# A message-passing kernel: TensorE's hundred units as a loop of four, picks from a ring that ScalarE fills, and a mark ring of four instead of five

## The chip, the cores and the metric

One Trainium2 chip, one of its cores. The metric is the device time of one execution in microseconds (us); lower is better. Before the change it is 11497.05 us, the median of three runs (11487.84 to 11501.35).

## What is computed

The graph has 12,500 nodes with 32 features and 200,000 edges, sorted by destination. Cut to what matters here:

```python
def grad(h):                                  # the sum over edges, in all twelve layers
    return segment_sum(h[src] * edge_weight[:, None], dst, N)

h = relu(layernorm(x))
for W, b in lift:                             # 8 layers
    g = l2_normalize(grad(h))
    h = l2_normalize(concatenate([h, g], 1) @ W + b)
for W, b in proj:                             # 4 layers
    h = tanh(concatenate([h, grad(h)], 1) @ W + b)
x = x + h
x = x + convolution(relu(layernorm(x)))       # per edge: a radial net mixes features and harmonics, then a sum by dst
```

## The kernel before, in words

The program has three stages. First (to about 2950 us) the edges are sorted into slots by pairs of node blocks, and for each group of slots two matrices of ones and zeros, the marks, are made and stored to memory. Then come the twelve layers (to about 7960 us), and last the convolution. The change is in the layers alone, apart from the size of the ring in which the marks are made.

**Tiling.** A node is a lane of one of 100 blocks. There are 20 source groups of 5 blocks (STEPS) and 5 chunks of 20 destination blocks (CHUNKS). A unit is one source group with one chunk, so a layer has 100 units (UNITS), chunk by chunk. A unit has 20 tiles of 128 slots (UNIT_TILES). Edges that find no slot are "spilled" and are added at the end of the layer from rows that POOL gathers with indirect DMAs (lines 751 and 760), paced by the units that are done.

**The features in three parts.** At the start of a layer VectorE splits `h` into three bf16 parts whose sum is `h` (`parts`, lines 1234 to 1237), and signals `parts_ready`. Products of bf16 parts with marks then add up to fp32 accuracy.

**A unit on the engines.** SyncE loads the unit's marks, the pick half and the place half, 320 KB each (`load_marks`, line 645), into slot q % RING of `mark_ring`; RING is 5. The load of a unit waits until the adds of the unit five before are done (`unit_added`, line 642). TensorE picks: 60 matmuls (`gather`, line 1811), with `parts` as weights and the pick marks as the moving operand, into two PSUM banks. ScalarE copies both banks into `picked` (line 1548). TensorE transposes five tiles (`turn_slots`, line 1826), so that slots are lanes. VectorE multiplies by the edge weights and splits the products into three parts, six operations (`weigh_unit`, lines 1144 to 1154). TensorE adds: 20 matmuls (`add_unit`, line 1843) with the place marks as weights, into `unit_sums`, which stay in four PSUM banks for a chunk. At the end of a chunk VectorE sums the parts of `unit_sums` into `hg` (`join_chunk`, line 1161), and TensorE clears the banks with four matmuls of zeros (`clear_unit_sums`, line 1834), which waits for `chunk_joined`.

**What sets the order.** Each engine has one stream, written out by hand, with waits on semaphores. TensorE's is in `add_chunk`: wait for the next unit's picks, transpose this unit, pick the next one, and add the one before. All 100 units of a layer stand in the stream one after another; only the loop over the layers (line 1865) turns back. At a chunk's end the last unit is added right behind the one before it. VectorE and ScalarE go through the 20 units of a chunk in a loop over chunks. SyncE's stream of `load_marks` is in the order of the units, two DMAs for each.

After the units TensorE waits for the last join, clears seven banks (line 1877), adds the spilled edges (line 1888), then makes the layer's dense part (lines 1899 and 1915); VectorE adds the spilled sums at line 1204. The loops of the convolution on TensorE turn back at line 1966.

Of the kernel before, what the change touches and what calls it, by code (L numbers as in the profile page):

```python
# [24 lines left out]
def build_gnn(nc, x, src, dst, edge_attr, edge_weight, lift_W, lift_b, proj_W, proj_b, w1, b1, w2, b2, out):  # L25
# [6 lines left out]
    F32, I32, BF16, FP8 = mybir.dt.float32, mybir.dt.int32, mybir.dt.bfloat16, mybir.dt.float8e4  # L32
    ALU = mybir.AluOpType
    ACT = mybir.ActivationFunctionType
    AX = mybir.AxisListType.X

    N, D = x.shape
    E = src.shape[0]
    LANES = 128
# [13 lines left out]
    CAP, SRC_PER_TILE = 25, 5  # L53
    SLOTS = CAP * SRC_PER_TILE
    STEPS = BLOCKS // SRC_PER_TILE
    CHUNKS, COLS_OF = 5, 5
# [37 lines left out]
    assert SRC_CHUNKS == 16  # L94

    UNIT_COLS = UNIT_TILES * LANES
    RING = 5
    assert STEPS % RING == 0 and UNITS % 2 == 0
    PICK_BANKS = ((0, 3), (3, 5))
    PICK_COLS = COLS_OF * CAP  # L100
# [63 lines left out]
    with ctx:  # L164
# [3 lines left out]
        def sem(name):  # L168
            return ctx.enter_context(nc.semaphore(name))
# [142 lines left out]
        ring_flat = space[:, carve.at - RING * 2 * UNIT_COLS // 4:carve.at]  # L312
        mark_ring = ring_flat.bitcast(FP8).rearrange("p (r k c) -> p r k c", r=RING, k=2)
        source_ring = ring_flat[:, 0:UNIT_COLS].bitcast(BF16).rearrange("p (s c) -> p s c", s=2)
        messages_at = carve.at
        message_words = carve(2 * UNIT_TILES * PARTS * D)
        message_parts = message_words.rearrange("p (k t c d) -> p k t c d", k=2, c=PARTS, d=D)
# [158 lines left out]
        table_stored = sem("table_stored")  # L476
        h_ready = sem("h_ready")
        parts_ready = sem("parts_ready")
        picks_loaded = [sem(f"picks_loaded{i}") for i in range(RING)]
        places_loaded = [sem(f"places_loaded{i}") for i in range(RING)]  # L480
        pair_gathered = sem("pair_gathered")
# [1005 lines left out]
        def _(act):  # L1487
# [48 lines left out]
            for lift, first, layers in ((True, 0, LIFTS), (False, LIFTS, PROJS)):  # L1536
                with act.Fori(first, first + layers, 1) as layer:
                    act.wait_ge(h_ready, layer + 1)
                    a.activation(hg[:, :, 0:D], h, ACT.Copy).then_inc(h_copied, 1)
                    with act.Fori(0, CHUNKS, 1) as j:  # L1540
                        for q in range(STEPS):
                            n = layer * UNITS + j * STEPS + q
                            if q != 1:
                                act.wait_ge(slots_turned, n + 1 - (1 if q == 0 else 2) + 1)
                            to = picked[:, q % 2, :, 0:SLOTS].rearrange("p c (k r) -> p k c r", k=SRC_PER_TILE)
                            for bank, (s0, s1) in enumerate(PICK_BANKS):
                                act.wait_ge(pair_gathered, 2 * n + bank + 1)
                                a.activation(to[:, s0:s1, :, :],  # L1548
                                             pair_picked[:, bank, 0:(s1 - s0) * PICK_COLS].rearrange(
                                                 "p (k c r) -> p k c r", k=s1 - s0, r=CAP), ACT.Copy  # L1550
                                             ).then_inc(pair_copied, 1)
                    if lift:
                        act.wait_ge(sums_joined, layer + 1)
                        a.activation(work, hg[:, :, D:2 * D], ACT.Square).then_inc(sums_squared, 1)
                        act.wait_ge(norm_floored, 2 * layer + 1)
                        a.activation(stat[:, :], stat[:, :], ACT.Sqrt).then_inc(norm_ready, 1)
                    for k in range(GROUPS):
                        act.wait_ge(turned_ready, layer * GROUPS + k + 1)
                        a.activation(hgT[:, k % 2, :], turned[:, k % 2, :], ACT.Copy).then_inc(turned_copied, 1)
                    act.wait_ge(biased, layer * OUTS + OUTS)  # L1560
                    if lift:
                        a.activation(h, work, ACT.Square).then_inc(sums_squared, 1)
                        act.wait_ge(norm_floored, 2 * layer + 2)
                        a.activation(stat[:, :], stat[:, :], ACT.Sqrt).then_inc(norm_ready, 1)
                    else:
                        a.activation(h, work, ACT.Tanh).then_inc(h_ready, 1)
# [139 lines left out]
        def _(pe):  # L1706
# [95 lines left out]
            pe.wait_ge(half_offsets_ready, 16)  # L1802
            pe.wait_ge(params_loaded, 16 * (6 + 6))

            def gather(layer, n, q):
                cells = mark_ring[:, q % RING, 0, :].rearrange("p (c g l) -> p c g l", g=LANE_GROUPS, l=LANES)
                for bank, (s0, s1) in enumerate(PICK_BANKS):
                    for s in range(s0, s1):
                        for c in range(PARTS):
                            for g in range(LANE_GROUPS):  # L1810
                                last = mm(pair_picked[D * g:D * (g + 1), bank, (s - s0) * PICK_COLS:(s - s0 + 1) * PICK_COLS],  # L1811
                                          parts[:, q * SRC_PER_TILE + s, c, :], cells[:, :, g, CAP * s:CAP * (s + 1)],
                                          start=c == 0, stop=c == PARTS - 1)
                    last.then_inc(pair_gathered, 1)

            def loads_of(layer, j, q):
                return (layer * CHUNKS + j) * (STEPS // RING) + q // RING + 1

            def await_picks(layer, j, q):
                pe.wait_ge(picks_loaded[q % RING], 16 * loads_of(layer, j, q))  # L1820

            def turn_slots(n, q):
                pe.wait_ge(pair_copied, 2 * n + 2)
# [10 lines left out]
                    mm(unit_sums[:, k, 0:SUMS_PER_BANK * PARTS * D], zeros_bf[:, 0:LANES],  # L1834
                       zeros_bf[:, 0:SUMS_PER_BANK * PARTS * D], start=True, stop=True)

            def add_unit(layer, j, n, q):
                pe.wait_ge(bf_ready, 2)
                pe.wait_ge(places_loaded[q % RING], 16 * loads_of(layer, j, q))
                pe.wait_ge(least_split, 2 * n + 2)  # L1840
                for t in range(UNIT_TILES):
                    to = (t % SUMS_PER_BANK) * PARTS * D
                    last = mm(unit_sums[:, t // SUMS_PER_BANK, to:to + PARTS * D],  # L1843
# [2 lines left out]
                              start=False, stop=True, skip_group_check=True)  # L1846
                last.then_inc(unit_added, 1)

            def add_chunk(layer, j, more):
                first = (layer * CHUNKS + j) * STEPS  # L1850
                for q in range(STEPS):
                    if q + 1 < STEPS or more:
                        await_picks(layer, j + (q + 1) // STEPS, (q + 1) % STEPS)
                    turn_slots(first + q, q)
                    if q + 1 < STEPS:
                        gather(layer, first + q + 1, q + 1)
                    elif more:
                        gather(layer, first + STEPS, 0)
                    if q == 1:
                        clear_unit_sums(layer * CHUNKS + j)  # L1860
                    if q:
                        add_unit(layer, j, first + q - 1, q - 1)
                add_unit(layer, j, first + STEPS - 1, STEPS - 1)

            with pe.Fori(0, LAYERS, 1) as layer:
                pe.wait_ge(parts_ready, layer + 1)
                await_picks(layer, 0, 0)
                mm(slots_of_unit[:, 0, :], zeros_bf[:, 0:LANES], zeros_bf[:, 0:D], start=True, stop=True)
                gather(layer, layer * UNITS, 0)
                for j in range(CHUNKS):  # L1870
                    add_chunk(layer, j, j + 1 < CHUNKS)

                turns = pe.value_load(spill_turns[0:1, 0:1], min_val=1, max_val=MAX_SPILL_TURNS)
                base = pe.value_load(spill_bases[0:1, bass.ds(layer, 1)], min_val=0, max_val=LAYERS * MAX_SPILL_TURNS)
# [167 lines left out]
```

## Time and profile before

| | |
|---|---|
| median of three runs | 11497.05 us |
| profiled execution | 11491.44 us |
| its span | 11489.8 us |
| instructions | 341,188 |
| granted TensorE clock, mean of the span | 0.795 of full speed |
| read from and written to memory | 1050.89 MB and 140.94 MB |

The span is from the first instruction to the last of one profiled execution; the execution's own time is 1.6 us longer. PE is TensorE's matmul, PEld its weight load, DVE is VectorE, ACT is ScalarE, POOL is GpSimd and SP is SyncE; PEldq and SPq are the sequencers of those engines. An instruction is named by its engine and the line of the kernel that issues it. "Idle before" is the time in which the engine stood still just before a group's instructions, with what ended it; "issue" stands there where no semaphore that the profile knows did.

### The profile page before, as it was taken

The page shows a single profiled execution, that of the slowest core. Times are in us where ns is not written, and L with a number is a line of the kernel's source. Part 1 is how long each engine was busy: PE and PEld are TensorE (multiplying, and loading weights), DVE is VectorE, ACT ScalarE, POOL GpSimd, SP SyncE. Part 2 cuts the span into 40 slices and gives each one's busy share as a digit, 9 for nine tenths or more (in the row PEclk, how much of TensorE's full clock was granted, in tenths as well). Part 3 has the DMA queues.
Part 4 walks back from the last instruction along what each step waited for, and adds up shares of the span by engine and source line. Part 5 has one row for each costly group of instructions (what it writes and reads, how often), then busy time and mean ns, then how long its engine had stood idle before and what let it go on. Part 6 is the DMA issues. An engine that isn't in the chain of part 4 may idle for free.

```text
span 11489.8 us, 341188 instructions
## 1 busy us (share of the span) xinstructions
PE 7439.1 (65%) x130026; PEld 4989.4 (43%) x130039; DVE 9304.2 (81%) x19089; ACT 3129.3 (27%) x7671; POOL 5310.8 (46%) x5027
## 2 busy tenths in 40 slices
PE   2555555300578777777777777876777777777773
PEld 2444444200566666666666666765222222222221
DVE  8777777547878777777777777877999999999995
ACT  0111111038322222222222222222444444444441
POOL 3777777500212311311311311222877777777772
PEclk9999999975889888888988988987555555555555
DMA  4111111148746546646645655753222222222221
GB/s 172 26 26 26 26 26 25 26 170 286 213 146 192 165 146 178 172 145 172 178 147 164 183 162 155 209 161 111 37 36 34 36 36 36 36 36 36 36 33 19
DMA packets 717935, 1211.35 MB, mean 105 GB/s; under 512 B 186448, under 2 KB 334067, under 8 KB 713635
## 3 DMA queue, kind: packets, MB, share of 16 engines
q1 hardware_dynamic: 434084, 1058.42, 29.4%
q0 software_dynamic: 146832, 69.31, 5.9%
q10 hardware_dynamic: 136012, 67.95, 2.5%
q8 instruction: 907, 14.86, 0.5%
q14 instruction: 100, 0.82, 0.0%
HBM read 1050.89 MB, written 140.94 MB: 104 GB/s over the span
## 4 chain that ended last, share of the span: by engine, by line
PE 30%; DVE 26%; issue 17%; DMA 3%; POOL 2%; DVEq 1%; ACT 1%; SPq 0%; POOLq 0%; ACTq 0%
PE psum L1843 10%; PE psum L1811 10%; PE psum L1826 6%; DVE space L1365 3%; DVE space L1398 2%; DVE space L1399 2%; DMA space<-src_rows 2%; DVE space L1361 2%; DVE space L1333 2%; PE psum L1888 2%; PE psum L1915 2%; DVE space L1410 2%; DVE space L1403 2%; DVE space L1343 2%; POOL space L778 1%
## 5 line engine op out<-in xcount | busy, mean ns | idle before, releaser
L778 POOL DMA_INDIRECT space<-feature_table,space x2000 | 2462.6, 1231 | 615.1 <-issue 614.8
L705 POOL TENSOR_TENSOR claim_out<-claim_in 128x1 f32<-128x1 f32 x443 | 99.3, 224 | 4706.3 <-DMA table<-space 2670.6
L1931 PE MATMUL psum<-w_mix,space 64*128 64x448 f32 x4144 | 1838.8, 984 | 0.0
L1548 ACT ACTIVATE space<-psum 128x375 f32<-128x375 f32 x2400 | 951.7, 435 | 2973.1 <-PE psum L1811 2925.7
L714 POOL DMA_INDIRECT slots<-space x1568 | 1506.4, 961 | 466.1 <-issue 412.2
L1144 DVE TENSOR_TENSOR space<-psum,space 128x320 f32<-128x320 f32 x2400 | 1066.0, 485 | 786.8 <-PE psum L1826 767.7
L1811 PE MATMUL psum<-space 128*32 128x125 fp8e4 x72000 | 1342.4, 224 | 278.7 <-issue 276.2
L1843 PE MATMUL psum<-space 128*128 128x96 bf16 x24000 | 1295.8, 208 | 204.9 <-issue 150.5
L1811 PEld LDWEIGHTS psum<-space 128*32 128x32 bf16 x72000 | 1080.3, 98 | 533.7 <-issue 528.2
L1843 PEld LDWEIGHTS psum<-space 128*128 128x128 fp8e4 x24000 | 1109.2, 97 | 359.0 <-issue 238.0
L760 POOL DMA_INDIRECT space<-table,space x864 | 1090.3, 1262 | 281.8 <-issue 281.8
L1154 DVE TENSOR_TENSOR space<-space 128x320 f32<-128x320 f32 x2400 | 1066.1, 485 | 0.0
L1150 DVE TENSOR_TENSOR space<-space 128x320 f32<-128x320 f32 x2400 | 1060.2, 483 | 0.0
L1826 PE MATMUL psum<-identity,space 128*128 128x128 f32 x6000 | 907.2, 283 | 80.1 <-ACT space L1548 42.7
L1751 PE MATMUL psum<-space 128*128 128x100 bf16 x1568 | 295.3, 278 | 824.9 <-DVE space L948 689.8
L1583 ACT ACTIVATE space<-space,b_col,w_col 128x256 f32<-128x256 f32 x518 | 310.2, 600 | 1637.8 <-PE psum L1931 1628.7
L1361 DVE TENSOR_TENSOR space<-psum,space 128x512 f32<-128x512 f32 x1036 | 704.6, 680 | 32.0 <-PE psum L1931 21.3
L1599 ACT ACTIVATE space<-columns,space 128x128 bf16<-128x128 f32 x2072 | 655.4, 387 | 185.6 <-issue 175.6
L1826 PEld LDWEIGHTS psum<-identity,space 128*128 128x128 f32 x6000 | 654.7, 143 | 107.5 <-ACT space L1548 57.0
L1928 PE MATMUL psum<-space,ones_bf 3*128 3x448 bf16 x2072 | 553.5, 531 | 209.3 <-DVE space L1365 135.5
L1951 PE MATMUL psum<-space 128*128 128x32 bf16 x6000 | 198.9, 186 | 729.9 <-DVE space L1417 729.9
L1931 PEld LDWEIGHTS psum<-w_mix,space 64*128 64x128 f32 x4144 | 502.2, 295 | 378.7 <-issue 378.7
(291 smaller groups left out, 11507.8 us busy)
## 6 DMA issues: line engine op xcount, KB each, us to landing
space<-marks SPq DMA_DIRECT2D x2400, 320.0 KB
space<-src_rows SPq DMA_DIRECT2D x102, 640.0 KB, 4.7
marks<-space SPq DMA_DIRECT2D x100, 640.0 KB, 3.2
space<-distances ACTq DMA_DIRECT2D x200, 320.0 KB
space<-block_ids SPq DMA_DIRECT2D x198, 200.0 KB
slots<-space SPq DMA_DIRECT2D x83, 448.0 KB, 9.3
space<-feature_table,space POOLq DMA_INDIRECT x2072, 2.7
slots<-space POOLq DMA_INDIRECT x1608, 2.1
```

The source lines that it names most:

```text
L714: g.indirect_dma_start(out=slots, out_offset=bass.IndirectOffsetOnAxis(ap=stage_row[:, s, c:c + 1], axis=0), in_=stage[:, s, c, :], in_off ...
L760: g.indirect_dma_start(out=spill_rows[0:GATHERED, t, :], out_offset=None, in_=table, in_offset=bass.IndirectOffsetOnAxis(ap=spill_rec[0:GA ...
L778: g.indirect_dma_start(out=gathered_rows[0:SLOTS, half, t, :], out_offset=None, in_=feature_table, in_offset=bass.IndirectOffsetOnAxis(ap= ...
L1144: v.tensor_tensor(row[:, half, :], slots_of_unit[:, half, :], slot_w[:, bass.ds(at * UNIT_TILES + k * HALF_TILES, HALF_TILES)].rearrange(" ...
L1150: v.tensor_tensor(left[:, half, :], row[:, half, :], tops[0][:, half, :], ALU.subtract).then_inc(left_split, 1)
L1154: v.tensor_tensor(least[:, half, :], left[:, half, :], tops[1][:, half, :], ALU.subtract).then_inc(least_split, 1)
L1361: v.tensor_tensor(prod_s[:, at, :, :], radial[:, bank, 0:MIX_S].rearrange("p t (u j) -> p t u j", j=2 * U), z[:, :, 0:2, :].rearrange("p t ...
L1548: a.activation(to[:, s0:s1, :, :], pair_picked[:, bank, 0:(s1 - s0) * PICK_COLS].rearrange("p (k c r) -> p k c r", k=s1 - s0, r=CAP), ACT.Copy
L1811: last = mm(pair_picked[D * g:D * (g + 1), bank, (s - s0) * PICK_COLS:(s - s0 + 1) * PICK_COLS], parts[:, q * SRC_PER_TILE + s, c, :], cel ...
L1826: last = nc.tensor.transpose(slots_of_unit[:, c * LANE_GROUPS:(c + 1) * LANE_GROUPS, :].rearrange("p t d -> p (t d)"), picked[:, q % 2, c, ...
L1843: last = mm(unit_sums[:, t // SUMS_PER_BANK, to:to + PARTS * D], mark_ring[:, q % RING, 1, t * LANES:(t + 1) * LANES], message_halves[:, q ...
L1931: last = mm(radial[:, 2 * ring + odd, 0:MIX_S + MIX_V], hidden[odd * HIDDEN:(odd + 1) * HIDDEN, slot, upper * LANES:(upper + 1) * LANES], ...
```

## The change

The ring of marks shrinks from five slots to four. In the freed room lies `staged`, a ring of four slots of 480 bf16 elements (5 blocks x 3 parts x 32). ScalarE fills it: three slots at the start of a layer, behind a wait for `parts_ready`, then after its copies for unit q the slot for unit q + 3, one more instruction per unit. TensorE's picks read their weights from `staged` instead of `parts`, and wait for `parts_staged` besides the marks. TensorE's stream no longer has 100 units written out: `unit_step` picks unit k + 2, adds unit k, waits for the marks of unit k + 3 and transposes unit k + 2; four such steps are the body of a loop that is turned five times for each chunk, with a loop over four chunks around it; the last chunk has a loop of its own of four turns, and its last four units are written out. The clearing of the sums stands at the beginning of each chunk, ahead of the step. Each `add_unit` begins with one more matmul, of zeros, onto one column of the sums. The load of a unit's marks waits for the adds of the unit four before it.

```diff
--- before.py
+++ after.py
@@ -94,7 +94,9 @@
     assert SRC_CHUNKS == 16
 
     UNIT_COLS = UNIT_TILES * LANES
-    RING = 5
+    RING = 4
+    STAGED_AHEAD = RING - 1
+    STAGED_OF_LAYER = UNITS + STAGED_AHEAD
     assert STEPS % RING == 0 and UNITS % 2 == 0
     PICK_BANKS = ((0, 3), (3, 5))
     PICK_COLS = COLS_OF * CAP
@@ -312,6 +314,8 @@
         ring_flat = space[:, carve.at - RING * 2 * UNIT_COLS // 4:carve.at]
         mark_ring = ring_flat.bitcast(FP8).rearrange("p (r k c) -> p r k c", r=RING, k=2)
         source_ring = ring_flat[:, 0:UNIT_COLS].bitcast(BF16).rearrange("p (s c) -> p s c", s=2)
+        staged = carve(RING, SRC_PER_TILE * PARTS * D // 2).bitcast(BF16)
+        carve.at += 2 * UNIT_COLS // 4 - RING * SRC_PER_TILE * PARTS * D // 2
         messages_at = carve.at
         message_words = carve(2 * UNIT_TILES * PARTS * D)
         message_parts = message_words.rearrange("p (k t c d) -> p k t c d", k=2, c=PARTS, d=D)
@@ -476,6 +480,7 @@
         table_stored = sem("table_stored")
         h_ready = sem("h_ready")
         parts_ready = sem("parts_ready")
+        parts_staged = sem("parts_staged")
         picks_loaded = [sem(f"picks_loaded{i}") for i in range(RING)]
         places_loaded = [sem(f"places_loaded{i}") for i in range(RING)]
         pair_gathered = sem("pair_gathered")
@@ -1537,6 +1542,16 @@
                 with act.Fori(first, first + layers, 1) as layer:
                     act.wait_ge(h_ready, layer + 1)
                     a.activation(hg[:, :, 0:D], h, ACT.Copy).then_inc(h_copied, 1)
+
+                    def stage_parts(q):
+                        at = (q % STEPS) * SRC_PER_TILE
+                        a.activation(staged[:, q % RING, :],
+                                     parts[:, at:at + SRC_PER_TILE, :, :].rearrange("p b c d -> p (b c d)"),
+                                     ACT.Copy).then_inc(parts_staged, 1)
+
+                    act.wait_ge(parts_ready, layer + 1)
+                    for q in range(STAGED_AHEAD):
+                        stage_parts(q)
                     with act.Fori(0, CHUNKS, 1) as j:
                         for q in range(STEPS):
                             n = layer * UNITS + j * STEPS + q
@@ -1549,6 +1564,7 @@
                                              pair_picked[:, bank, 0:(s1 - s0) * PICK_COLS].rearrange(
                                                  "p (k c r) -> p k c r", k=s1 - s0, r=CAP), ACT.Copy
                                              ).then_inc(pair_copied, 1)
+                            stage_parts(q + STAGED_AHEAD)
                     if lift:
                         act.wait_ge(sums_joined, layer + 1)
                         a.activation(work, hg[:, :, D:2 * D], ACT.Square).then_inc(sums_squared, 1)
@@ -1802,22 +1818,20 @@
             pe.wait_ge(half_offsets_ready, 16)
             pe.wait_ge(params_loaded, 16 * (6 + 6))
 
-            def gather(layer, n, q):
+            def gather(q):
                 cells = mark_ring[:, q % RING, 0, :].rearrange("p (c g l) -> p c g l", g=LANE_GROUPS, l=LANES)
                 for bank, (s0, s1) in enumerate(PICK_BANKS):
                     for s in range(s0, s1):
                         for c in range(PARTS):
                             for g in range(LANE_GROUPS):
                                 last = mm(pair_picked[D * g:D * (g + 1), bank, (s - s0) * PICK_COLS:(s - s0 + 1) * PICK_COLS],
-                                          parts[:, q * SRC_PER_TILE + s, c, :], cells[:, :, g, CAP * s:CAP * (s + 1)],
+                                          staged[:, q % RING, (s * PARTS + c) * D:(s * PARTS + c + 1) * D], cells[:, :, g, CAP * s:CAP * (s + 1)],
                                           start=c == 0, stop=c == PARTS - 1)
                     last.then_inc(pair_gathered, 1)
 
-            def loads_of(layer, j, q):
-                return (layer * CHUNKS + j) * (STEPS // RING) + q // RING + 1
-
-            def await_picks(layer, j, q):
-                pe.wait_ge(picks_loaded[q % RING], 16 * loads_of(layer, j, q))
+            def await_picks(layer, rounds, q):
+                pe.wait_ge(parts_staged, layer * STAGED_OF_LAYER + rounds * RING + q + 1)
+                pe.wait_ge(picks_loaded[q % RING], 16 * (layer * (UNITS // RING) + rounds + q // RING + 1))
 
             def turn_slots(n, q):
                 pe.wait_ge(pair_copied, 2 * n + 2)
@@ -1834,10 +1848,11 @@
                     mm(unit_sums[:, k, 0:SUMS_PER_BANK * PARTS * D], zeros_bf[:, 0:LANES],
                        zeros_bf[:, 0:SUMS_PER_BANK * PARTS * D], start=True, stop=True)
 
-            def add_unit(layer, j, n, q):
-                pe.wait_ge(bf_ready, 2)
-                pe.wait_ge(places_loaded[q % RING], 16 * loads_of(layer, j, q))
-                pe.wait_ge(least_split, 2 * n + 2)
+            def add_unit(layer, rounds, q):
+                pe.wait_ge(places_loaded[q % RING], 16 * (layer * (UNITS // RING) + rounds + 1))
+                pe.wait_ge(least_split, 2 * (layer * UNITS + rounds * RING + q) + 2)
+                mm(unit_sums[:, 0, 0:1], zeros_bf[:, 0:LANES], zeros_bf[:, 0:1], start=False, stop=True,
+                   skip_group_check=True)
                 for t in range(UNIT_TILES):
                     to = (t % SUMS_PER_BANK) * PARTS * D
                     last = mm(unit_sums[:, t // SUMS_PER_BANK, to:to + PARTS * D],
@@ -1846,29 +1861,38 @@
                               start=False, stop=True, skip_group_check=True)
                 last.then_inc(unit_added, 1)
 
-            def add_chunk(layer, j, more):
-                first = (layer * CHUNKS + j) * STEPS
-                for q in range(STEPS):
-                    if q + 1 < STEPS or more:
-                        await_picks(layer, j + (q + 1) // STEPS, (q + 1) % STEPS)
-                    turn_slots(first + q, q)
-                    if q + 1 < STEPS:
-                        gather(layer, first + q + 1, q + 1)
-                    elif more:
-                        gather(layer, first + STEPS, 0)
-                    if q == 1:
-                        clear_unit_sums(layer * CHUNKS + j)
-                    if q:
-                        add_unit(layer, j, first + q - 1, q - 1)
-                add_unit(layer, j, first + STEPS - 1, STEPS - 1)
+
+            def unit_step(layer, rounds, k):
+                gather(k + 2)
+                add_unit(layer, rounds, k)
+                await_picks(layer, rounds, k + 3)
+                turn_slots(layer * UNITS + rounds * RING + k + 2, k + 2)
 
             with pe.Fori(0, LAYERS, 1) as layer:
-                pe.wait_ge(parts_ready, layer + 1)
                 await_picks(layer, 0, 0)
                 mm(slots_of_unit[:, 0, :], zeros_bf[:, 0:LANES], zeros_bf[:, 0:D], start=True, stop=True)
-                gather(layer, layer * UNITS, 0)
-                for j in range(CHUNKS):
-                    add_chunk(layer, j, j + 1 < CHUNKS)
+                gather(0)
+                await_picks(layer, 0, 1)
+                turn_slots(layer * UNITS, 0)
+                gather(1)
+                await_picks(layer, 0, 2)
+                turn_slots(layer * UNITS + 1, 1)
+                with pe.Fori(0, CHUNKS - 1, 1) as j:
+                    clear_unit_sums(layer * CHUNKS + j)
+                    with pe.Fori(0, STEPS // RING, 1) as m:
+                        for k in range(RING):
+                            unit_step(layer, j * (STEPS // RING) + m, k)
+                clear_unit_sums(layer * CHUNKS + CHUNKS - 1)
+                with pe.Fori(0, STEPS // RING - 1, 1) as m:
+                    for k in range(RING):
+                        unit_step(layer, m + (CHUNKS - 1) * (STEPS // RING), k)
+                last = UNITS // RING - 1
+                unit_step(layer, last, 0)
+                gather(3)
+                add_unit(layer, last, 1)
+                turn_slots(layer * UNITS + UNITS - 1, 3)
+                add_unit(layer, last, 2)
+                add_unit(layer, last, 3)
 
                 turns = pe.value_load(spill_turns[0:1, 0:1], min_val=1, max_val=MAX_SPILL_TURNS)
                 base = pe.value_load(spill_bases[0:1, bass.ds(layer, 1)], min_val=0, max_val=LAYERS * MAX_SPILL_TURNS)
```

## Rows read from the trace of the kernel before

**Rows 1.** The page's first part: busy time, share of the span, instructions.

```profile
PE 7439.1 (65%) x130026; PEld 4989.4 (43%) x130039; DVE 9304.2 (81%) x19089; ACT 3129.3 (27%) x7671; POOL 5310.8 (46%) x5027
```

**Rows 2.** Chain of waits, first and last layer: start us, us, what.

```profile
2952.71 3.64 DVE space L1237
...
3319.65 3.50 DVE space L1204
...
7570.95 3.64 DVE space L1237
...
7930.66 3.50 DVE space L1204
```

**Rows 3.** Lines 1811, 1843, layer 12: durations ns, first and last start.

```profile
L1811 PE MATMUL psum<-space x6000: 217/220/310, 7574.9 to 7888.1; 128*32 128x125 fp8e4 x194
...
L1843 PE MATMUL psum<-space x2000: 202/205/279, 7582.9 to 7893.6; 128*128 128x96 bf16 x182
```

**Rows 4.** Timeline of layer 2: start us, us, engine, line, [idle before].

```profile
3394.17 0.73 PE L1826 MATMUL psum<-identity,space 128*128 128x128 f32 x5
...
3394.83 0.86 PEld L1811 LDWEIGHTS psum<-space 128*32 128x32 bf16 x60 [0.17 <-issue]
...
3396.68 0.73 PE L1826 MATMUL psum<-identity,space 128*128 128x128 f32 x5
```

**Rows 5.** Windows: PE, PEld, DVE, ACT, POOL busy us; clock, DMA share, GB/s.

```profile
2960.00:3320.00 360.00, 290.06 (x8895) 248.73 (x8894) 289.26 (x659) 78.72 (x198) 90.72 (x78) 0.94 0.66 189
...
3394.40:3396.90 2.50, 2.50 (x87) 2.23 (x86) 2.49 (x7) 0.76 (x2) 1.02 (x1) 1.00 0.94 283
...
8800.00:8864.10 64.10, 50.02 (x240) 15.75 (x240) 63.01 (x116) 26.28 (x67) 49.89 (x43) 0.50 0.21 36
```

**Rows 6.** The timeline at a chunk's end.

```profile
3450.56 0.98 PE L1834 MATMUL psum<-zeros 128*128 128x480 bf16 x4 [1.56 <-DVE space L1161]
```

**Rows 7.** Groups by line, all layers: busy us, mean ns | idle before.

```profile
L1843 PEld LDWEIGHTS psum<-space 128*128 128x128 fp8e4 x24000 | 1109.2, 97 | 359.0 <-issue 238.0
...
L1811 PEld LDWEIGHTS psum<-space 128*32 128x32 bf16 x71940 | 1078.8, 98 | 533.6 <-issue 528.2
...
L1826 PEld LDWEIGHTS psum<-identity,space 128*128 128x128 f32 x5995 | 653.8, 143 | 106.8 <-ACT space L1548 56.2 <-issue 46.6
L1548 ACT ACTIVATE space<-psum 128x375 f32<-128x375 f32 x1199 | 585.9, 489 | 2739.7 <-PE psum L1811 2702.5 <-issue 30.9 <-PE psum L1826 6.4
```

**Rows 8.** The page's DMA queues, whole span: packets, MB, share of 16 engines.

```profile
q8 instruction: 907, 14.86, 0.5%
```

**Rows 9.** Queues and DMA issues, layers alone (last number: us to landing).

```profile
q8 instruction: 897, 14.70, 1.2%
...
space<-slots POOLq DMA_DIRECT2D x11, 504.0 KB, 4.6
```

**Rows 10.** Branches of two TensorE loops: ns min/median/max, first and last.

```profile
L1865 PEldq COMPARE_BRANCH  x12: 73/3586/3856, 3359.8 to 7956.7; - x12
...
L1966 PEldq COMPARE_BRANCH  x40: 76/208/248, 8079.3 to 10585.2; - x40
```

**Rows 11.** Chain of waits where marks held up the transposes.

```profile
3602.62 0.41 PE psum L1843 x5
...
3603.19 7.34 DMA space<-marks
3610.53 0.24 issue
```

**Rows 12.** SyncE's timeline: a pair of mark loads.

```profile
3583.90 0.85 SPq L645 DMA_DIRECT2D space<-marks  x2
```

**Rows 13.** Windows from that issue on, columns as in rows 5.

```profile
3583.90:3585.50 1.60, 1.35 (x64) 1.18 (x63) 0.80 (x3) 0.08 (x1) 0.00 (x0) 1.00 0.36 50
3585.50:3587.10 1.60, 1.60 (x41) 1.40 (x29) 1.60 (x6) 0.68 (x2) 0.00 (x0) 1.00 0.93 358
```

**Rows 14.** What line 1826 waited for in the layers: us, times.

```profile
  DMA space<-marks: 4.9, 4
```

## The prediction

> **What bounds the kernel now.** I began with the page: TensorE is busy 65% and VectorE 81% of the span [rows 1]. The profiled execution took 11491.44 us, 5.6 us under the median of the three runs, 11497.05; sums are made against it. The change touches only the twelve message-passing layers, so I cut those out next. In the chain of waits the unit work of a layer begins after the last of VectorE's splits (line 1237) and ends ahead of the join at line 1204; from the end of the one to the start of the other the first layer takes 363.3 us and the last 356.1, and the mean of the twelve is 361.8 [rows 2]. In layer 12 the first pick matmul starts at 7574.9 and the last add matmul at 7893.6 [rows 3], 318.9 us with its own length; 37.2 of the 356.1 are therefore spills and clearing. So a layer's 100 units take **325 us in the mean**, 3900 of 11490.
>
> An undisturbed stretch of the timeline shows what a unit costs: its transposes start at 3394.17, the next unit's at 3396.68 [rows 4]. The period is 2.50 us, and TensorE and VectorE are each busy for all of such a window (2.50 and 2.49) [rows 5]: both bound it. So 100 units should take 250 us. The start of a layer adds some 6.5 (pipe to fill, slow clock), and I put each of the four chunk ends at 4.5: the adds of a chunk's last unit are not hidden behind a pick, and the clearing waits for VectorE's join (1.56 us in the one shown) [rows 6]. That makes 274. The other 50 us are in the groups by line: the weight loads at lines 1811, 1843 and 1826 followed 528, 238 and 47 us of idleness marked "issue" [rows 7]. Of that, 0.17 us a unit is the ordinary step after the transposes [rows 4], 204 us; the remaining 609 are 51 us a layer. No semaphore explains them, but the queue of kind "instruction" does: 907 packets of 16 KB in the program [rows 8], 897 of them in the layers [rows 9], 75 a layer. TensorE's stream is 100 units written out, 17,000 matmuls and weight loads, read from memory in every layer, and at 170 in 2.5 us it outruns its packets.
>
> **Step 1: the loop of four.** Its body is 4 x (60 + 20 + 5 + 1) = 344 matmuls and as many weight loads. Does a turn back reload them? Two rows bound that: the branch of the layer loop, whose body is all 100 units, took 3.586 us in the median, the branch of the convolution's loop 0.208 [rows 10]. That one has 240 matmuls and 240 loads in a turn [rows 5], and only 10 instruction packets were read outside the layers [rows 8, 9], so its forty turns reloaded nothing. 688 is 1.4 times 480, thus nearer to the 0.208 row than to the 3.586 one. The branch lies behind five transposes on which TensorE is still working, so I cost it at nothing; with that cover gone it is 0.2 x 24 = 5 us a layer. The 50 us of stalls go. Leaving one loop and entering the next can still miss: I keep one 3.5 us a layer.
>
> The Trainium skill speaks against this step (Runtime: NRT & Kernel Launch, "Instruction fetch mechanics"): a taken branch whose target lies outside the current window of two 16-KiB pages stalls for a fetch, and full unrolling is to be preferred. By that rule this body would miss on every turn; that is rival C, priced below from rows.
>
> **Step 2: order and chunk ends.** In steady state the order (picks two units ahead, adds, transposes) is what it was. Each unit gets one more matmul, of one column; with its weight load it costs between 0 (loads overlap matmuls) and 0.14 us (a weight load at 1826 [rows 7]). I take 0.06, since its operand is narrow. A unit is then 2.56. At a chunk end the last adds no longer stand alone, but the clearing now sits ahead of a pick and waits for one weighing (2.5 us) and the join's four reductions; I put the gap between adds there at 6.2, so a chunk end costs 3.7 instead of 4.5. Together 256 + 6.5 + 4 x 3.7 = **277 us**, if nothing else is waited for.
>
> **Step 3: ScalarE's copies.** 480 elements; 375 from PSUM take 489 ns [rows 7], in proportion 0.63 us. ScalarE then has 1.5 us of work in 2.5. The copy for unit n+3 comes behind the copies of unit n, with about 1 us to the next pick result, and hides there. Only the first copy of a layer is bare, 0.8 us with its semaphore. If ScalarE were late, the transposes would wait, and then VectorE.
>
> **Step 4: the ring of four.** This decides, I think. A unit's marks (picks 320 KB, places 320 KB) go into the slot that the adds free. Before, the load of unit n+5 starts when the adds of n are done, and its picks are awaited behind the adds of n+2: two periods later. After, the load of n+4 starts then, and TensorE awaits it behind the adds of n+1: one period, 2.56 us. The wait stands ahead of the transposes of n+3; transposes, the next picks and the next adds are queued behind it, and VectorE behind the transposes.
>
> How long is a load? Where it is waited for, the chain shows it whole: adds end, 0.16 us of SyncE's registers, the DMA, 0.24 us until the transposes start [rows 11]. The DMA took 7.34 us in that case, with POOL's indirect DMAs for spilled edges beside it. An isolated pair, issued at 3583.90 [rows 12], moved 80 KB in its first 1.6 us and 573 KB in the next 1.6 [rows 13]: the picks' half had arrived after 2.3 us, all after 3.2; I say 2.8 for the picks. In the 2.5-us pace the DMA engines are 94% busy at 283 GB/s [rows 5] against 358 for the isolated pair, which stretches a load by some 0.5. A 504-KB load by POOL in the layers takes 4.6 [rows 9]. I take **3.3 us**, nearest to the isolated pair, with 2.3 and 4.6 as ends.
>
> Since one wait holds up everything, two units take load and work once: 0.16 + 3.3 + 0.24 + 2.56 = 6.26, that is 3.13 a unit, 0.57 over the work. Some 90 of the 100 units pay it (behind a chunk end the loads have caught up): 51 us. POOL is busy with spilled gathers for 91 of layer 1's 360 us [rows 5]; for 30 units beside them I take 4.2 us, between 3.3 and 7.3 but near the first, since such long loads are rare: 0.9/2 x 30 = 13 us. So 277 + 51 + 13 + 3.5 + 0.8 = **345 us a layer** against 325: +20.5, x 12 = +246, and 11491 + 246 = 11,737. I say **11,740 us**. What lies outside the layers stays.
>
> The break-even is near: the layer comes to 325 where the mean load, spills included, is 3.13 us.
>
> **Rivals.** Under 0.2% (23 us) can't be told from no change with this kernel.
> A (forecast): marks late at nearly every other unit, with loads of 3.3 us outside the spills, 3.1 to 3.7 as its own range: 11,640 to 11,960. 0.65.
> B (not slower): with the instruction packets gone and loads 3 us apart each pair is as good as isolated, 2.8 throughout: 5.76 for two units, 2.88, 0.32 x 90 = 29; 277 + 29 + 4 = 310; -15 x 12 gives 11,310. For it: the isolated pair. Against: the spills stay, and bursts fill the DMA engines whenever they run. It decides below 3.13 us. 0.18.
> C (turns back miss): 24 turns x 3.5 = 84 us a layer; in each a load lands, which saves about 1.2, net 2.3 x 24 = 55 more: 12,400. For it: the 3.586 row. Against: the 0.208 row at 480 instructions. 0.08.
> D (marks are never late, so streaming them four ahead is enough, as the change's words have it): 277 + 4 = 281, -44 x 12: 10,960. It needs loads of 2.2 us, less than the isolated pair's bytes take. 0.04.
> No change, between A and B: 0.05.
>
> **The numbers.** Predicted is A's value. The range goes down to 11,400 (loads of 2.8 to 2.9, part of B) and up to 11,960; C, D, the rest of B and the edge of A are out, about 0.2. Faster 0.22 (B, D), same 0.05, slower 0.73 (A, C).
>
> **What would show it.** Right: the 16-KB packets fall from 75 a layer to under 20; "issue" ahead of the picks' weight loads nearly goes; the transposes, which waited for marks 4 times and 4.9 us in all [rows 14], wait for them hundreds of times; gaps between units pair up to 6.3 us; VectorE idles on transposes; chunk ends show 6.2. Wrong: the period stays at 2.5 to 2.6, or the transposes wait for ScalarE, or the small loop's branch has a median over 3 us.

## The result, and the profile after

The changed kernel takes 11628.65 us (median of four runs, 11611.63 to 11636.87) against 11498.39 before; the ratio is 1.0113, 95% interval 1.0096 to 1.0130. It is slower, as forecast, but by 130 us where some 245 were forecast. Its profiled execution has a span of 11635.2 us, 145 us more than before; it took 11636.87 us, 8 over the median.

The busy shares are nearly those of before (ScalarE's is 32% instead of 27%, by its new copies). One number on the page is not the same at all, the last one here:

```profile
PE 7503.0 (64%) x131226; PEld 5023.0 (43%) x131239; DVE 9309.2 (80%) x19089; ACT 3711.9 (32%) x8907; POOL 5325.0 (46%) x5027
...
q8 instruction: 199, 3.26, 0.1%
```

The 16-KB instruction packets fell from 907 [rows 8] to 199, from 75 a layer to 16. What they had cost is in the groups by line, in the layers alone (the picks are now line 1827, the transposes 1840, the adds 1858, ScalarE's new copies 1548):

```profile
L1827 PE MATMUL psum<-space 128*32 128x125 fp8e4 x71940 | 1290.0, 224 | 12.3 <-issue 11.8
L1858 PE MATMUL psum<-space 128*128 128x96 bf16 x24000 | 1245.6, 205 | 0.0
...
L1858 PEld LDWEIGHTS psum<-space 128*128 128x128 fp8e4 x24000 | 1097.9, 96 | 0.0
L1827 PEld LDWEIGHTS psum<-space 128*32 128x32 bf16 x71940 | 1070.5, 98 | 243.2 <-issue 242.7
...
L1840 PE MATMUL psum<-identity,space 128*128 128x128 f32 x5997 | 900.0, 282 | 566.3 <-DMA space<-marks 518.2 <-ACT space L1548 26.7 <-ACT space L1563 12.0
L1548 ACT ACTIVATE space<-space 128x480 bf16<-128x480 bf16 x1232 | 736.3, 599 | 86.3 <-DVE space L1242 86.3
L1840 PEld LDWEIGHTS psum<-identity,space 128*128 128x128 f32 x5995 | 644.9, 142 | 677.5 <-issue 651.2 <-ACT space L1563 18.2
```

Beside [rows 7]: the picks' weight loads had waited 528 us for "issue"; now 243, which is the ordinary 0.2 us a unit. The adds' had waited 238; now nothing. In their place the transposes wait 518 us for marks, where it had been 4.9 [rows 14]. The 651 us of "issue" ahead of the transposes' own weight loads (46.6 before) are mostly the same stretches seen from the weight loads: the wait for marks stands ahead of both, and the profile names the marks only at the matmuls. The waits name who pays, with the total, the times and the longest:

```profile
DVE space L1149 <- PE psum L1840: 911.9, 928, 6.2
...
PE psum L1840 <- DMA space<-marks: 518.2, 637, 5.5
```

VectorE's wait for the transposes is no new thing. The kernel before had it too, behind the stalls for code, and less often:

```profile
DVE space L1144 <- PE psum L1826: 767.7, 583, 7.8
```

Only the difference, 144 us, is what VectorE lost by the change.

The chain of waits shows the mechanism link by link (start, us, what):

```profile
3413.03 0.90 PE psum L1858 x20
3413.93 0.02 issue
3413.95 2.77 DMA space<-marks
3416.72 0.35 issue
3417.07 0.74 PE psum L1840 x5
3417.81 0.97 PE psum L1827 x60
3418.78 0.11 PE psum L1854
3418.89 0.91 PE psum L1858 x20
3419.79 0.02 issue
3419.81 2.77 DMA space<-marks
3422.57 0.35 issue
3422.92 0.74 PE psum L1840 x5
```

The adds of a unit end, a load starts, TensorE stands until it lands, then does one unit's transposes, picks and adds, and the next such turn begins: 5.85 us from the transposes at 3417.07 to those at 3422.92, and in that time two units go by, since the unit between runs while the load is under way. That is 2.93 us a unit against 2.50 [rows 4].

The loops' branch and layer 12's first pick and last add:

```profile
L1882 PEldq COMPARE_BRANCH  x240: 76/208/249, 2975.1 to 7969.9; - x120
```

```profile
L1827 PE MATMUL psum<-space x6000: 217/220/310, 7696.5 to 8028.7; 128*32 128x125 fp8e4 x194
...
L1858 PE MATMUL psum<-space x2000: 203/204/278, 7704.2 to 8034.1; 128*128 128x96 bf16 x182
```

Layer 12's unit work is now 337.8 us (8034.1 - 7696.5 + 0.2) against 318.9. Measured so for every layer, the mean is 336.0 against 324.7; unrounded, 11.2 us x 12 = 135 us. The wait for the first copy and its semaphore adds 0.6 us a layer. Together this is 142 of the 145 us.

### The profile page after: what moved, and what is told of

Its sections match the earlier page's. It is cut to its first block, busy times and chain, and to the rows that moved or that the text cites. A ratio compares the mean times of both kernels' runs of the same rounds, so it can differ in the third digit from the quotient of the medians.

```text
span 11635.2 us, 348256 instructions
## 1 busy us (share of the span) xinstructions
PE 7503.0 (64%) x131226; PEld 5023.0 (43%) x131239; DVE 9309.2 (80%) x19089; ACT 3711.9 (32%) x8907; POOL 5325.0 (46%) x5027
## 4 chain that ended last, share of the span: by engine, by line
DVE 24%; PE 20%; DMA 16%; issue 16%; POOL 2%; DVEq 1%; ACT 1%; SPq 1%; POOLq 0%; ACTq 0%
DMA space<-marks 13%; PE psum L1827 6%; PE psum L1858 5%; PE psum L1840 4%; DVE space L1370 3%; DVE space L1404 2%; DMA space<-src_rows 2%; DVE space L1403 2%; DVE space L1366 2%; DVE space L1338 2%; PE psum L1912 2%; PE psum L1939 2%; DVE space L1415 2%; DVE space L1408 2%; DVE space L1348 2%
## 5 line engine op out<-in xcount | busy, mean ns | idle before, releaser
L1827 PE MATMUL psum<-space 128*32 128x125 fp8e4 x72000 | 1291.8, 224 | 12.3 <-issue 11.8
L1858 PE MATMUL psum<-space 128*128 128x96 bf16 x24000 | 1245.6, 205 | 0.0
L765 POOL DMA_INDIRECT space<-table,space x864 | 1101.9, 1275 | 282.4 <-issue 282.4
L1548 ACT ACTIVATE space<-space 128x480 bf16<-128x480 bf16 x1236 | 738.5, 599 | 94.5 <-DVE space L1242 94.5
```

Of the source, the lines that this page charges most:

```text
L765: g.indirect_dma_start(out=spill_rows[0:GATHERED, t, :], out_offset=None, in_=table, in_offset=bass.IndirectOffsetOnAxis(ap=spill_rec[0:GA ...
```

## The experiments

**Theory M:** the loop removed the stalls for code, some 40 to 50 us a layer, and the ring of four put a wait for marks in their place that is larger. **Rival C:** the cost lies in what the loop brought with it (the extra matmul, the branches, ScalarE's copies), not in the ring. Below, "units" is the mean over twelve layers from the first pick matmul to the last add matmul, and "load" is the mean time from the issue of a pick load to the last increment of its semaphore, both worked out from the trace. The ratios are to the kernel before, measured beside each group of four experiments: 11506.28 us beside the first four, 11484.31 us beside the last four. Times compared across the two groups are therefore uncertain by some 20 us; the unit times from the traces are the better measure there.

**Ring of four, everything else as before.**

```diff
-    RING = 5
+    RING = 4
...
+        carve.at += 2 * UNIT_COLS // 4
         messages_at = carve.at
```

> The kernel before with RING = 4 and nothing else of the change: 100 units written out, weights read from parts, no copies by ScalarE. Theory M (the marks' wait is what the change pays, code loading is what it saves): TensorE's transposes wait for marks some 400 to 600 us in all, and the code-loading stalls stay but partly lie in the same gaps, so the layer's units take 340 to 360 us against 325 before and 336 after; 11,680 to 11,920 us. If the two losses simply added (50 + 47 a layer) it would be 12,050. Rival C (the cost lies in the loop, the extra matmul or ScalarE's copies, not in the ring): no change from before, 11,498 within 25.

Measured: 11887.98 us, ratio 1.0336 (1.0318 to 1.0353). Units 357.7 us. Its waits (here the picks are line 1812; the profile puts the wait for marks at the transposes' line 1827):

```profile
PEld psum L1827 <- issue: 646.3, 654, 5.8
PE psum L1827 <- DMA space<-marks: 549.4, 575, 5.7
PEld psum L1812 <- issue: 384.1, 1402, 2.3
```

The ring alone costs 33 us a layer over the kernel before, and the wait for marks is there with no loop, no copies and no extra matmul. Rival C falls as the cause of the wait. The two losses don't add to their sum (that would be 12,050): the picks' "issue" fell from 528 to 384 us; I read it so that code arrives while TensorE stands for marks. From this kernel to the changed one the rest of the change is worth 21.7 us a layer (357.7 - 336.0), not the 50 of the stalls. (The 646 us of "issue" at the transposes' weight loads are, as above, mostly the wait for marks.)

**The wait behind the transposes.**

```diff
                 add_unit(layer, rounds, k)
-                await_picks(layer, rounds, k + 3)
                 turn_slots(layer * UNITS + rounds * RING + k + 2, k + 2)
+                await_picks(layer, rounds, k + 3)
+                mm(pair_picked[:, 0, 0:1], zeros_bf[:, 0:LANES], zeros_bf[:, 0:1], start=True, stop=True)
```

> The changed kernel with the wait for the marks of unit k+3 moved behind the transposes of unit k+2, where the picks need it; one more one-column matmul carries the wait. Theory M: two units then take 0.18 + load + 0.35 + about 2.07 instead of 2.70, with loads of 2.9 to 3.1 about 2.8 a unit instead of 3.05, 22 to 28 us a layer less: 11,290 to 11,370 us. Rival C: the wait only moves and everything stays, 11,600 to 11,660.

Measured: 11348.12 us, ratio 0.9858 (0.9839 to 0.9877). Units 312.5 us, 23.5 less than in the changed kernel, inside 22 to 28. Moving one wait behind five transposes turns a kernel that is 1.1% slower than before into one that is 1.4% faster. The transposes and with them VectorE no longer stand behind marks that they don't need.

**Pick marks loaded two units earlier.** The pick half of a slot is free as soon as the unit is picked, two units before its adds; only the place half must wait for them. In SyncE's stream load_half(1, ...) loads the places of a unit and load_half(0, ...) its picks, and PICKS_AHEAD is 2:

```diff
                 def load_marks(j, q, more=True):
                     sp.wait_ge(unit_added, layer * UNITS + j * STEPS + q + 1)
-                    for half, loaded in enumerate((picks_loaded, places_loaded)):
-                        ...
+                    load_half(1, j, q)
+                    if more:
+                        load_half(0, j, q + PICKS_AHEAD)
...
+                for q in range(RING, RING + PICKS_AHEAD):
+                    sp.wait_ge(pair_gathered, 2 * (layer * UNITS + q - RING) + 2)
+                    load_half(0, 0, q)
```

> The changed kernel with the pick half of the marks loaded two units earlier: the load of the picks of unit n+6 is issued with that of the places of unit n+4, behind the adds of unit n, since the picks' half of the slot is free once unit n+2 is picked. Same ring, same bytes. Theory M: no pick is late, units take 2.53 to 2.6 us, chunk ends 6.2: 277 to 290 us a layer against 336, so 10,930 to 11,090 us; instruction packets 16 a layer as after. Rival C: 11,600 or more. A third possibility, that the DMA engines can't keep up at 640 KB in 2.53 us with the spills' gathers beside: 11,150 to 11,300.

Measured: 10993.11 us, ratio 0.9558 (0.9534 to 0.9581). Units 282.4 us. It keeps the ring of four, the loop, the copies and the extra matmul, and beats both kernels. What is left of the wait, and what the clearing waits for at the 48 chunk ends:

```profile
PE psum L1860 <- DVE space L1178: 122.5, 48, 2.6
...
PE psum L1852 <- DMA space<-marks: 36.6, 29, 2.8
```

So loading the picks earlier was worth 336.0 - 282.4 = 53.6 us a layer, and 3 us a layer of the wait are still there. With marks in time the rest of the change (the loop, the order at chunk ends, the copies, the extra matmul) is worth 324.7 - 282.4 = 42.3 us a layer.

**The same, with each chunk's 20 units written out.**

```diff
-                    with pe.Fori(0, STEPS // RING, 1) as m:
+                    for m in range(STEPS // RING):
                         for k in range(RING):
                             unit_step(layer, j * (STEPS // RING) + m, k)
...
-                with pe.Fori(0, STEPS // RING - 1, 1) as m:
+                for m in range(STEPS // RING - 1):
```

> The same with early picks, but each chunk's 20 units written out in TensorE's stream (a loop over chunks whose body is 20 units, the last chunk written out too), so that code is loaded as before while no marks are late. Theory M: the code-loading stalls come back, 35 to 50 us a layer over picks_early, 73 to 76 instruction packets a layer: 11,400 to 11,600 us. If the body stayed in TensorE's instruction memory it would equal picks_early; rival C puts the cost in the loop and expects this one to be faster than picks_early.

Measured: 11709.16 us, ratio 1.0178 (1.0162 to 1.0195). Units 342.0 us. The expectation missed: 11,400 to 11,600 and 73 to 76 packets a layer were forecast. The direction is M's, and the two kernels differ in nothing but the loop: written out, a layer takes 60 us more. That is 17 us more than the kernel before lost to picks_early. Two rows show where the rest is, the branch of the loop over chunks and the packets in the layers:

```profile
L1892 PEldq COMPARE_BRANCH  x48: 76/5008/8923, 3023.3 to 8038.3; - x48
```

```profile
q8 instruction: 993, 16.27, 1.4%
```

Of the 48 branches 36 are taken, and these last 4.0 to 8.9 us, 5.6 in the mean, or 17 us a layer. TensorE does not lose all of it: at the three chunk ends with a taken branch the time from one unit's adds to the next is 10.3 us in the mean against 6.6 in picks_early, 11 us a layer together, while at the fourth, where the code goes straight on, it is 6.0. There are 83 packets a layer instead of 75; that code fetched ahead past the branch is thrown away would explain them, but is my reading. The body of 20 units waits for code at each taken turn; the body of four units didn't at 192.

**Half the bytes.** The pick half's load in the changed kernel, cut from 320 to 160 KB; half of the marks is left out of the loads, and the picks read old ones there.

```diff
-                        words = slice(half * UNIT_COLS // 4, (half + 1) * UNIT_COLS // 4)
+                        words = slice(half * UNIT_COLS // 4, (half + 1) * UNIT_COLS // 4 - (1 - half) * (UNIT_COLS // 8))
```

> The changed kernel with the pick half's load cut to half its bytes (160 of 320 KB; the marks of the other half of the columns are left out of the loads in the layers, so picks use stale marks there). Theory M: the wait goes by the time until the pick load's semaphore. If most of a load of 2.9 us is a fixed part, halving the bytes takes 0.3 to 0.5 us off, 0.15 to 0.25 a unit, and 13 to 23 us a layer: 11,350 to 11,470 us. Were the loads bound by bytes (2.9 in proportion), 1.4 us would go and no pick be late: 11,000. Rival C: 11,600 or more.

Measured: 11257.41 us, ratio 0.9802 (0.9782 to 0.9821). Units 303.6 us, load 2.37 us against 3.12. Half of the bytes took 0.75 us off, not 0.3 to 0.5, and the time missed its window by 93 us on the low side; the direction and the rule are M's. Its wait for marks, which was 518 us in the changed kernel:

```profile
PE psum L1840 <- DMA space<-marks: 126.6, 152, 3.3
```

By these two points 160 KB are worth 0.75 us and some 1.6 us of a load are fixed (2.37 - 0.75), an estimate that holds only if the fewer bytes of all loads together did nothing else. I had put the fixed part higher.

**One unit earlier instead of two.** Against the kernel with picks loaded two units earlier:

```diff
-    PICKS_AHEAD = 2
+    PICKS_AHEAD = 1
```

> As picks_early but with the pick half loaded one unit earlier instead of two: a load has two periods (5.1 us) until it is awaited, as in the kernel before. Theory M: only loads beside the spills' gathers are late, 0 to 6 us a layer more than picks_early: 10,990 to 11,070 us.

Measured: 11092.42 us, ratio 0.9652 (0.9629 to 0.9674). Units 290.5 us, 8.1 more than picks_early; up to 6 were expected, and the time missed its range of 10,990 to 11,070 by 22 us. Its wait for marks:

```profile
PE psum L1852 <- DMA space<-marks: 103.1, 91, 5.0
```

A load may take two periods here, as in the kernel before, where marks were waited for 4.9 us in all. But two periods are 5.1 us here, and they were 6.5 us in the mean there (2 x 324.7 / 100), because the stalls for code stretched them: the same distance in units is a shorter time.

**The extra matmul twice.**

```diff
-                mm(unit_sums[:, 0, 0:1], zeros_bf[:, 0:LANES], zeros_bf[:, 0:1], start=False, stop=True,
-                   skip_group_check=True)
+                for _ in range(2):
+                    mm(unit_sums[:, 0, 0:1], zeros_bf[:, 0:LANES], zeros_bf[:, 0:1], start=False, stop=True,
+                       skip_group_check=True)
```

> picks_early with the one-column matmul at the head of each unit's adds issued twice. By the undisturbed period (2.53 against 2.50 before) one such matmul costs 0.03 us where TensorE bounds: +36 us over picks_early, 11,010 to 11,050. By the 0.06 of the prediction it would be +72. If VectorE bounds the unit (2.49), less than 20.

Measured: 11028.79 us, 36 over picks_early, ratio 0.9605 (0.9586 to 0.9624). The undisturbed periods are 2.55 to 2.56 us against 2.53, so one such matmul is 0.03 us where TensorE bounds. The units' time rose less, from 282.4 to 283.9 us or 18 us in all, so the matmul costs somewhere between 18 and 36 us of picks_early; the 36 compares times of two groups. What the one in the changed kernel costs, where marks are waited for, was not measured.

**The body turned by one place.**

```diff
             def unit_step(layer, rounds, k):
-                gather(k + 2)
                 add_unit(layer, rounds, k)
                 await_picks(layer, rounds, k + 3)
                 turn_slots(layer * UNITS + rounds * RING + k + 2, k + 2)
+                gather(k + 3)
...
+                gather(2)
                 with pe.Fori(0, CHUNKS - 1, 1) as j:
...
                 unit_step(layer, last, 0)
-                gather(3)
```

> picks_early with the loop's body turned by one place: adds, wait, transposes, then the picks of unit k+3, so that at a chunk's end the picks stand ahead of the clearing and run while VectorE joins. About 1 us less at each of 48 chunk ends and nothing elsewhere: 10,930 to 10,970 us. If the join is not what the clearing waits for, no change from picks_early.

Measured: 11006.58 us, ratio 0.9586 (0.9567 to 0.9604), no gain over picks_early; 10,930 to 10,970 were expected, so this one missed. Units 282.4 us in both. The chunk ends did gain 1.6 us in the mean (5.0 from adds to adds instead of 6.6), but the loop's turn now costs. TensorE's timeline with the turn (picks, then the extra matmul, the adds, the transposes):

```profile
3477.26 1.04 PE L1839 MATMUL psum<-space 128*32 128x125 fp8e4 x60
3478.70 0.17 PE L1866 MATMUL psum<-zeros 128*128 128x1 bf16 x1 [0.41 <-issue]
3478.73 1.03 PE L1870 MATMUL psum<-space 128*128 128x96 bf16 x20
3479.60 0.72 PE L1852 MATMUL psum<-identity,space 128*128 128x128 f32 x5
```

Every fourth unit takes 2.93 to 3.00 us instead of 2.53. The branch itself is the same 0.208 us. My reading is that behind the picks, 120 short instructions in some 1.0 us, the sequencer has no lead to turn back in, and that behind five transposes of 0.7 us together it has.

## Why the prediction was right, and where its size was off

**The stalls for code (step 1).** Right. The branch of the four-unit loop took 0.208 us in the median, exactly the lower row of the two; the packets fell to 16 a layer ("under 20"). The cover of the branch was named rightly: picks_early's period is 2.53 at the turns as elsewhere, and with the cover gone (the turned body) it costs about 0.4 us a turn, 8 to 10 us a layer and not the 5 that I gave. The Trainium skill's rule (Runtime: NRT & Kernel Launch, "Instruction fetch mechanics"), by which a taken branch with its target outside the window of two 16-KiB pages stalls, did not decide here: a body of 344 matmuls and as many loads turned back 192 times at 0.21 us. For a body of 20 units the trace agrees with its direction: 5.6 us in the mean of 36 taken turns.

**Order and chunk ends (step 2).** The base was put at 277 + 3.5 + 0.8 = 281 us a layer; picks_early has 282.4, with 3 us of waits for marks in them. The extra matmul is 0.03 us, not 0.06; the chunk ends take 6.2 us in the median and 6.6 in the mean, where 6.2 was forecast.

**ScalarE's copies (step 3).** Forecast 0.63 us, measured 0.599. They hide: the transposes waited 26.7 us for them in all twelve layers, 2 us a layer.

**The ring of four (step 4).** The mechanism was right: the transposes wait 637 times, VectorE behind them, and the pair of units goes by the load. Its size was put at 51 + 13 = 64 us a layer and measures 53.6. The step that was mis-sized is the load. I took 3.3 us, and 4.2 beside the spills' gathers, 3.6 over the 90 units that pay; the trace after has 2.9 and about 3.5, 3.12 in all. My two figures fit the kernel before, whose loads take 3.4 and about 4.3 us, and the change itself made them shorter.

The reason that I gave for the long loads is not what the traces show. The isolated pair had pointed to 2.8, and I added 0.5 because the engines moved fewer bytes per second at a pace of 2.5 us. The traces tell the loads apart by what moved beside them. This is the mean time of a pick load with none of the spills' packets beside it, in us (number of loads); an instruction packet counts from 0.5 us before the issue until the landing:

| | before | ring of four, written out | changed |
|---|---|---|---|
| no instruction packet beside it | 2.98 (131) | 2.95 (274) | 2.90 (655) |
| one beside it | 3.45 (470) | 3.30 (418) | 3.02 (54) |

Without such packets the pace matters little: loads that follow the last one by 2.4 to 2.7 us take 3.02 us before and 2.92 in the changed kernel, against 2.85 and 2.89 for those over 4.5 us behind it. Most of the 0.5 us goes with the instruction packets, and the loop took these away. A longer load has more time to meet a packet, which makes the difference look larger than it is; with the packets of the first 2.6 us alone counted it is still 3.20 against 3.48 before, and 3.04 against 3.40 in the written-out kernel, at like spacings. Rival B had this right, instruction packets gone and loads nearly as short as the isolated pair; its 2.8 throughout was not, because of the spills.

Another term went the other way. I wrote 0.16 + load + 0.24 + 2.56 for two units, 2.96 beside the load. The chain after shows 0.02 + load + 0.35 + 2.72 (from the transposes at 3417.07 to the end of the adds at 3419.79), 3.09: the reaction is 0.35 in three of four units, and the stretch from the transposes to the end of the adds is longer than a period, because without the wait the next transposes begin before the last adds have ended, which I didn't count. The balance a layer: the load was 0.48 too long in the mean, 0.48/2 x 90 = 22 us too much; the rest was 0.13 too short, 6 us too little, and a unit's own work 0.03 too long, so that 3 us more of the period is wait. 64 - 22 + 6 + 3 = 51. Measured were 53.6, and 57 with the 3 us that picks_early still waits, so that some 6 us a layer stay unexplained.

Rivals C (turns miss) and D (marks never late) are refuted by the branch's row and by the 637 waits. One of the signs that I named tells nothing: VectorE idled on the transposes before as well, 768 us against 912.

**What is open.** The instruction packets' part in the load's time is read from loads of the same trace set side by side; no run changes them alone. No run has the loop with the ring of five. Why a first wait in three of four units takes 0.35 us to release was not tried either; in the written-out kernel with the ring of four it is 0.24 in all of them, so it came with another part of the change.

## What to carry to other kernels

When a change takes a slot from a ring of buffers, the distance between the start of a load and the wait for it shrinks with it: here from two periods to one, which does not cover a load of 2.9 us when a unit could take 2.5. And when a loop takes an engine's stalls away, each period that is left as distance is a shorter time. Count the distance from the event that starts a load to the instruction that waits, in periods of the new kernel, and put it beside the load's time; if it is short, first ask whether the wait can stand one instruction group later and whether part of the buffer is free earlier, before paying with another slot. Tried one at a time, the first was worth 24 us a layer and the second 54, and neither cost memory.

## What the runs showed of the hardware that was not expected

At the end of a body of 20 units a taken branch cost 5.6 us in the mean and up to 8.9, more than the 3.6 of the layer loop's, and 8 packets a layer more were read than in straight code. The same 0.208-us branch is free behind five fp32 transposes and costs 0.4 us of TensorE's time behind 60 small matmuls. Outside the spills a load of 320 KB took 2.9 us in the mean and one of 160 KB 2.24. A 16-KB packet of instructions beside a load of 320 KB went with some 0.3 to 0.5 us more for that load.
